# Ternary weights made in three passes on VectorE, GpSimd and ScalarE, instead of two on VectorE

### What does this kernel compute?

```python
x = x + attn(_layernorm(x), Wqkv, Wproj, bproj)   # softmax over the 16 heads of one token
x = x + ffn(_layernorm(x), w_gate, w_up, w_down)

def _weight_quant(w):
    scale = 1.0 / jnp.clip(jnp.mean(jnp.abs(w)), 1e-05)
    wq = jnp.clip(jnp.round(w * scale), -1.0, 1.0) / scale
    return w + jax.lax.stop_gradient(wq - w)

def _act_quant(x):
    scale = 127.0 / jnp.clip(jnp.max(jnp.abs(x), axis=-1, keepdims=True), 1e-05)
    xq = jnp.clip(jnp.round(x * scale), -128.0, 127.0) / scale
    return x + jax.lax.stop_gradient(xq - x)

def _bitlinear(x, w):
    return jnp.einsum('bsi,oi->bso', _act_quant(x), _weight_quant(w))

# ffn:
gate = jax.nn.silu(_bitlinear(x, w_gate))
up = _bitlinear(x, w_up)
return _bitlinear(gate * up, w_down)
```

### What was edited?

The two passes of VectorE on each piece (less than the lower threshold; greater than the upper, minus the first) become three: VectorE clamps the piece to plus or minus the mean, in place; GpSimd multiplies by the reciprocal of the mean and adds a rounding constant, in place; ScalarE subtracts the constant and writes the fp8 piece, one slot later. The sums of a piece are made, on VectorE, behind the clamp of the next one, and its store, on GpSimd, behind the scale pass of the next one. The load that GpSimd issues at piece p is now that of piece p+1, behind the scale pass of p and the conversion of p-1; before, it was that of piece p+2, behind the quantization of p. The slots of the pieces are moved.

```diff
@@ -45,7 +45,7 @@
 TAIL_EV_DVE = (0, 2, 4, 6)
 TAIL_EV_ACT = (1, 3, 5, 7)
 
-QUANT_SLOTS = (1, 4, 6, 8, 10, 12, 13, 15, 16, 18, 19)
+QUANT_SLOTS = (0, 2, 4, 6, 8, 10, 12, 15, 17, 19, 21)
 
 
 def _consts():
@@ -122,6 +122,7 @@
         nthr = e(nc.sbuf_tensor("nthr", [128, 4], F32))
         thr = e(nc.sbuf_tensor("thr", [128, 4], F32))
         wm127 = e(nc.sbuf_tensor("wm127", [128, 4], F32))
+        rscale = e(nc.sbuf_tensor("rscale", [128, 4], F32))
         gam = e(nc.sbuf_tensor("gam", [128, 64], F32))
         agm = e(nc.sbuf_tensor("agm", [128, 8], F32))
         ln2 = e(nc.sbuf_tensor("ln2", [128, 96], F32))
@@ -135,7 +136,7 @@
             "s_stg0", "s_stg1", *[f"s_qo{i}" for i in range(8)], "s_tq", "s_tqd",
             *[f"s_wc{c}" for c in range(8)], *[f"s_rw{i}" for i in range(6)],
             "s_xb", "s_rl0", "s_rl1", "s_out0", "s_out1",
-            "a_abs", "t_sum", "v_scale", "v_q",
+            "a_abs", "t_sum", "v_scale", "v_cl", "g_mg", "a_q",
             "g_zero", "v_st1", "g_rs1", "v_xn", "t_xnT", "a_xnT", "t_qkv", "a_qkv",
             "t_S", "v_s1", "a_exp", "v_pT", "t_Vt", "a_Vt", "t_AV", "a_AV", "u_AV", "t_pj", "v_pe",
             "v_tq", "g_ts", "v_st2", "g_rs", "v_xm", "a_xf", "s_xT0", "s_xT1", "v_xs",
@@ -171,7 +172,6 @@
         pT = [at(f"pT{i}", [128, 512], BF16, 184 * KB + KB * i) for i in range(4)]
         p_sb = at("p_sb", [128, 512], BF16, 188 * KB)
         c_mask = at("c_mask", [128, 512], BF16, 189 * KB)
-        neg8 = at("neg8", [128, D], FP8, 190 * KB)
         stage = [at(f"stage{i}", [128, D], F32, 191 * KB + 4 * KB * i) for i in range(2)]
         q8 = [at(f"q8_{i}", [128, D], FP8, 199 * KB + KB * i) for i in range(8)]
         tq = at("tq", [128, 4 * D], FP8, 207 * KB)
@@ -439,10 +439,16 @@
 
                 g.dma_start(out=stage[n % 2][:], in_=quant_src(n % NQ)).then_inc(SM[f"s_stg{n % 2}"], 16)
 
+            def magic(p):
+
+                st, w = stage[(NQ + p) % 2], quant_matrix(p)
+                g.wait_ge(SM["v_cl"], p + 1)
+                g.tensor_scalar(st[:], st[:], rscale[:, w:w + 1], MAGIC, ALU.mult, ALU.add).then_inc(SM["g_mg"], 1)
+
             def quant_store(p):
                 i, r = p // 6, p % 6
                 m, qd, src = i % 4, i // 4, q8[p % 8]
-                g.wait_ge(SM["v_q"], p + 1)
+                g.wait_ge(SM["a_q"], p + 1)
                 if r in (0, 2, 3):
                     o = (0, 0, 1, 2)[r]
                     g.dma_start(out=wgu_h[2 * qd:2 * qd + 2, :, o, m, :].rearrange("c p f -> p c f"),
@@ -452,8 +458,6 @@
                 if r == 5:
                     g.dma_start(out=wdn_h[1:3, :, i, :].rearrange("o p f -> p o f"),
                                 in_=src[:].rearrange("p (o f) -> p o f", o=2)).then_inc(SM[f"s_qo{p % 8}"], 16)
-                if p + 2 < NQ:
-                    stage_load(NQ + p + 2)
                 if i >= 1:
                     down_sum(i - 1, r)
                 if p == NQ - 1:
@@ -536,16 +540,24 @@
                     if n0 <= it < n1:
                         for p in slot_pieces(it, c, np1, n0, SUM_SLOTS):
                             g.wait_ge(SM["a_abs"], p + 1)
-                            stage_load(p + 2)
+                            if p + 2 < NQ + 2:
+                                stage_load(p + 2)
                     if n1 <= it < nt:
                         for p in slot_pieces(it, c, np2, n1, QUANT_SLOTS):
-                            quant_store(p)
+                            magic(p)
+                            if p >= 1:
+                                g.wait_ge(SM["a_q"], p)
+                                if p + 1 < NQ:
+                                    stage_load(NQ + p + 1)
+                                quant_store(p - 1)
                     if 1 <= it and it + 1 < nt and c == 9:
                         rstd(it + 1)
                     if it == nt - 1 and c == 5:
                         rstd_ffn(0)
                     if it == nt - 1 and c == 14:
                         rstd_ffn(1)
+                    if it == nt - 1 and c == 16:
+                        quant_store(NQ - 1)
                     if it == nt - 1 and c == 23:
                         rstd_ffn(2)
             def load_ring(j, h):
@@ -924,10 +936,24 @@
                 sc.wait_ge(SM[f"s_stg{p % 2}"], 16 * (p // 2 + 1))
                 sc.activation(stage[p % 2][:], stage[p % 2][:], AF.Abs, accum_out=acc_sb[:, sum_column(p):sum_column(p) + 1]).then_inc(SM["a_abs"], 1)
 
+            def to_integer(p):
+
+                st = stage[(NQ + p) % 2]
+                sc.wait_ge(SM["g_mg"], p + 1)
+                if p >= 8:
+                    i8, r8 = (p - 8) // 6, (p - 8) % 6
+                    if has_store(p - 8):
+                        sc.wait_ge(SM[f"s_qo{p % 8}"], 16 * stores_in_slot(p % 8, p))
+                    if r8 < 4:
+                        sc.wait_ge(SM["v_tq"], 4 * i8 + 4)
+                    else:
+                        sc.wait_ge(SM["g_ts"], 4 * i8 + 4)
+                sc.activation(q8[p % 8][:], st[:], AF.Copy, bias=-MAGIC, saturate=False).then_inc(SM["a_q"], 1)
+
             def take_p1(n):
                 if n == 0:
                     sc.wait_ge(SM["t_S"], 2 * nt)
-                    sc.wait_ge(SM["v_q"], NQ)
+                    sc.wait_ge(SM["a_q"], NQ)
                     sc.wait_ge(SM["v_tq"], 64)
                     sc.wait_ge(SM["g_ts"], 64)
                     for s in range(8):
@@ -992,6 +1018,9 @@
                     if n0 <= it < n1:
                         for p in slot_pieces(it, c, np1, n0, SUM_SLOTS):
                             abs_sum(p)
+                    if n1 <= it and c >= 1:
+                        for p in slot_pieces(it, c - 1, np2, n1, QUANT_SLOTS):
+                            to_integer(p)
                     if it == nt - 1 and c == 9:
                         x_round(0)
                     if it == nt - 1 and c == 20:
@@ -1140,8 +1169,9 @@
                 v.drain()
                 TS(wm127[:, 0:3], thr[:, 0:3], 1.0 / (D * FI), 1e-5, ALU.mult, ALU.max)
                 v.drain()
-                TS(thr[:, 0:3], wm127[:, 0:3], 0.5, None, ALU.mult)
-                TS(nthr[:, 0:3], wm127[:, 0:3], -0.5, None, ALU.mult).then_inc(SM["v_scale"], 1)
+                v.reciprocal(rscale[:, 0:3], wm127[:, 0:3])
+                TS(thr[:, 0:3], wm127[:, 0:3], 1.0, None, ALU.mult)
+                TS(nthr[:, 0:3], wm127[:, 0:3], -1.0, None, ALU.mult).then_inc(SM["v_scale"], 1)
                 v.drain()
                 TS(wm127[:, 0:2], wm127[:, 0:2], 1.0 / 127.0, None, ALU.mult)
                 TS(wm127[:, 3:4], wm127[:, 2:3], -1.0, None, ALU.mult)
@@ -1151,23 +1181,16 @@
                 n, w = NQ + p, quant_matrix(p)
                 st = stage[n % 2]
                 v.wait_ge(SM[f"s_stg{n % 2}"], 16 * (n // 2 + 1))
-                TS(neg8[:], st[:], nthr[:, w:w + 1], None, ALU.is_lt, saturate=False)
-                if p >= 8:
-                    i, r = (p - 8) // 6, (p - 8) % 6
-                    if has_store(p - 8):
-                        v.wait_ge(SM[f"s_qo{p % 8}"], 16 * stores_in_slot(p % 8, p))
-                    if r >= 4:
-                        v.wait_ge(SM["g_ts"], 4 * i + 4)
-                v.drain()
-                STT(q8[p % 8][:], st[:], thr[:, w:w + 1], neg8[:], ALU.is_gt, ALU.subtract,
-                    saturate=False).then_inc(SM["v_q"], 1)
-                v.drain()
-                weight_sum(p // 6, p % 6)
+                TS(st[:], st[:], thr[:, w:w + 1], nthr[:, w:w + 1], ALU.min, ALU.max).then_inc(SM["v_cl"], 1)
+                if p >= 1:
+                    weight_sum((p - 1) // 6, (p - 1) % 6)
 
             def weight_sum(i, r):
 
                 u1, g1, u2, g2 = [q8[(6 * i + n) % 8][:] for n in range(4)]
                 t2, t3, t1, nt4 = [tq[:, 1024 * o:1024 * (o + 1)] for o in range(4)]
+                if r >= 2:
+                    v.wait_ge(SM["a_q"], 6 * i + min(r, 3) + 1)
                 if r == 2:
                     if i >= 1:
                         v.wait_ge(SM["s_tq"], 32 * i)
@@ -1357,6 +1380,8 @@
                     if n1 <= it:
                         for p in slot_pieces(it, c, np2, n1, QUANT_SLOTS):
                             quantize(p)
+                    if it == nt - 1 and c == 16:
+                        weight_sum(15, 5)
                     if it == nt - 1 and c == 4:
                         ln_stats(0)
                     if it == nt - 1 and c == 7:
```

### What does the profiler show before the change?

One profiled execution on the slowest core, in us unless ns is written; L12 is line 12 of the kernel. 1 busy time (PEld: TensorE's weight loads), 2 busy tenths in 40 slices (PEclk: granted clock), 3 DMA queues, 4 the chain that ended last, 5 costly groups with the idle time before them and its releaser, 6 DMA issues.

```text
span 3613.7 us, 90468 instructions; the slowest of 8 cores (3574.7 to 3613.7 us)
## 1 busy us (share of the span) xinstructions
PE 3479.1 (96%) x34530; PEld 1950.7 (54%) x34562; DVE 2656.3 (74%) x3511; ACT 1535.5 (42%) x1967; POOL 1145.2 (32%) x1596
## 2 busy tenths in 40 slices
PE   7899999999989999999999999999999999999999
PEld 6677777766767644444444444444444444444444
DVE  3343337887778878788878887788878887888786
ACT  3555554433334343344334433444334433443343
POOL 1111112333333223343334333343334333433341
PEclk9999999999999999999999999999999999999999
DMA  9666665556665767778777887788787777787776
GB/s 213 189 189 189 209 209 173 180 186 187 202 195 180 230 178 174 176 185 190 175 177 185 189 172 173 183 185 184 174 182 182 189 172 183 183 191 170 183 177 196
DMA packets 498022, 672.04 MB, mean 186 GB/s; under 512 B 355712, under 2 KB 355968, under 8 KB 495744
## 3 DMA queue, kind: packets, MB, share of 16 engines
q0 software_dynamic: 105840, 356.60, 37.2%
q1 hardware_dynamic: 391760, 309.66, 35.1%
HBM read 501.49 MB, written 89.13 MB: 163 GB/s over the span
## 4 chain that ended last, share of the span: by engine, by line
PE 81%; DVE 6%; DMA 5%; DVEq 4%; issue 3%; ACT 1%; POOL 0%; SPq 0%; ACTq 0%; POOLq 0%
PE pp L759 40%; PE pp L792 20%; PE pp L626 11%; PE pp L707 5%; DVE q L1162 2%; DVEq L1161 1%; PE pp L628 1%; DMA x_ln<-x 1%; DMA stage<-wdT 1%; PE pp L608 1%; DMA xk<-xnb 1%; DMA stage<-wuT 1%; PE pp L687 1%; DMA wgu<-wgu_scr 1%; DMA stage<-wgT 1%
## 5 line engine op out<-in xcount | busy, mean ns | idle before, releaser
L759 PE MATMUL pp<-wgu,xk 128*128 128x512 fp8e4 x4096 | 946.2, 379 | 3.8 <-ACT T L945 3.0
L556 POOL DMA_DIRECT2D ring<-wdn_scr x860 | 471.0, 548 | 1311.2 <-PE pp L792 1172.7
L792 PE MATMUL pp<-ring,dA 128*128 128x512 fp8e4 x3472 | 836.7, 380 | 1.1 <-DMA ring<-wdn_scr 1.1
L628 PE MATMUL pp<-xn_fm,wqkv_sb 128*64 128x256 bf16 x6144 | 752.9, 279 | 13.8 <-issue 13.8
L626 PE MATMUL pp<-xn_fm,wqkv_sb 128*64 128x256 bf16 x6144 | 752.0, 279 | 13.5 <-issue 7.5
L759 PE MATMUL pp<-wgu,xS 128*128 128x512 fp8e4 x3072 | 714.9, 379 | 5.5 <-DVE T L1238 5.4
L626 PEld LDWEIGHTS pp<-xn_fm,wqkv_sb 128*64 128x64 bf16 x6144 | 657.4, 112 | 68.5 <-issue 46.2
L628 PEld LDWEIGHTS pp<-xn_fm,wqkv_sb 128*64 128x64 bf16 x6144 | 657.5, 112 | 12.4 <-issue 12.4
L759 PEld LDWEIGHTS pp<-wgu,xk 128*128 128x128 f16 x4096 | 399.9, 98 | 488.3 <-issue 9.0
L792 PEld LDWEIGHTS pp<-ring,dA 128*128 128x128 f16 x3472 | 339.9, 98 | 412.0 <-issue 4.2
L759 PEld LDWEIGHTS pp<-wgu,xS 128*128 128x128 f16 x3072 | 299.6, 98 | 370.3 <-issue 16.1
(11 more groups left out here) (122 smaller groups left out, 3335.1 us busy)
## 6 DMA issues: line engine op xcount, KB each, us to landing
ring<-wdn_scr POOLq DMA_DIRECT2D x860, 256.0 KB, 4.4
x_ln<-x SPq DMA_DIRECT2D x64, 512.0 KB, 7.5
stage<-wuT POOLq DMA_DIRECT2D x64, 512.0 KB, 4.7
stage<-wgT POOLq DMA_DIRECT2D x64, 512.0 KB, 5.1
x_res<-x SPq DMA_DIRECT2D x64, 512.0 KB, 10.6
stage<-wdT POOLq DMA_DIRECT2D x64, 512.0 KB, 5.2
xnew_scr<-x_res SPq DMA_DIRECT2D x64, 512.0 KB, 6.2
xnb<-xnew_scr SPq DMA_DIRECT2D x64, 512.0 KB, 4.7
```

Source lines behind the costliest of these rows:

```text
L556: g.dma_start(out=ring[w % 6][:], in_=dn_source(h)).then_inc(SM[f"s_rw{w % 6}"], 16)
L628: ins = t.matmul(bank[64:128, hh * 256:(hh + 1) * 256], w, xf[:, m * 512 + 256:(m + 1) * 512], start=(m == 0), stop=(m == 7))
L759: ins = t.matmul(bank[:, h * 512:(h + 1) * 512], row[:, m * 128:(m + 1) * 128], w[:, m * 512:(m + 1) * 512], start=(m == 0 and i in (0, 1, ...
L792: ins = t.matmul(P[4 + i % 2][:], rows[i][:, m * 128:(m + 1) * 128], wt[:, (m % 4) * 512:(m % 4 + 1) * 512], start=(m == 0 and i in (0, 1, ...
```

### How long did it take before?

| what | value |
|---|---|
| time, median of 3 runs | 3617.49 us (3612.46 to 3909.26) |
| profiled execution: its own time | 3615.22 us |
| profiled execution: span of the slowest core | 3613.7 us |
| TensorE busy | 3479.1 us, 96% of the span |
| VectorE busy | 2656.3 us, 74% |
| ScalarE busy | 1535.5 us, 42% |
| GpSimd busy | 1145.2 us, 32% |
| first and last start of a piece's quantization | 554.4 and 1220.6 us |

### What was predicted before the run?

TensorE was taken to set the pace, with VectorE having slack. The one-piece loop adds 82 us, less 10 for VectorE's relief and some 10 for absorbed lag: about 60 us more, 3678 us, 3610 to 3755 in 8 of 10 cases.

### What happened to the run time?

The edit cost 3.2% of the run time.

The changed kernel took 1.0324 times the time before (95% interval 1.0302 to 1.0345), some 117 us more. Its profiled execution took 3734.94 us, with a span of 3733.4 us, where that of before had a span of 3613.7 us. (In some of the runs of every kernel here the cores of one die, or of both, ran at a lower granted clock; those are left out of the times and ratios, and where a traced execution was one of them, a core of the other die is read.)

A forecast was written before the change was run, and what follows sets the result against it.

The forecast's parts named there:

- The closed loop: Weight staging: GpSimd's load of p+1 waits for scale pass, clamp and load of p; 82 us more over the pieces.
- the 20 us taken off for relief and lag: Subtracted from 82 us: 10 for VectorE's lighter work, some 10 for lag the chain absorbs at its end.
- The loop takes 7.9 us: Per piece: load to landing 5.0 us, clamp 0.87, scale pass 1.38, hand-overs and queueing guessed at 0.65.
- Each us in the loop costs 95 us: Staging: the loop's excess over the old 7.04 us a piece counts 95 times, 82 us in all.
- ScalarE's evacuations wait, and TensorE with them: ScalarE takes pieces in order between evacuations of TensorE's banks, so a slow loop delays both; no separate size.
- The rival, that the loads land in 4 us and the loop closes in 6.9 us: Loads issued ahead of stores land sooner, the loop fits TensorE's pace, only relief shows: 3605 us; no separate chance given.

### Why the prediction pointed the right way and fell short by half

The forecast was about 60 us more, 1.7%, with the greatest chance on a change within 2%; it was 117 us, 3.2%. The closed loop was there as forecast. What failed is the loop's length, put at 7.9 us a piece, which was 8.36 on the core whose trace was read, the slowest, and 8.17 in the mean of the eight cores, and the 20 us taken off for relief and lag, which did not show in the time.

The main cause of the 3.2% is the place of the load. With two staging buffers, GpSimd issued the load of piece p+1 behind the scale pass of piece p, so that one load at a time was in flight, and load, clamp and scale pass formed a closed loop of 8.36 us a piece, where the pieces had come every 7.01 us (8.17 and 6.98 in the mean of the eight cores). Two statements of GpSimd swapped, so that the load goes out as soon as the buffer is free and the scale pass follows, brought the ratio to the kernel before from 1.0324 to 0.9991 (0.9963 to 1.0018), with every new pass in place. The other way round, the late load and the moved slots put into the kernel before, with its two VectorE passes, gave 1.0334 (1.0299 to 1.0369).

- *The late load closes a loop that is slower than TensorE's pace.* Right, and shown both ways by those two runs.
- *The loop takes 7.9 us.* Too short by 0.46 us on the core read, worth 95 x 0.46 = 44 us, and by 0.27 us or 26 us in the mean of the eight. On the core read, in means: the load took 5.5 us from issue to landing for the 5.0 forecast, the clamp 0.81 for 0.87, the scale pass 1.67 for 1.38, the hand-overs 0.4 for 0.65. The 5.0 us was a median, and a closed loop pays for every late load: its 96 landings had a median of 4.7 us, a mean of 5.5 and a longest of 11.2. That the median served as well as it did is luck, for in the kernel before the mean was 6.1 us, and with that the loop would have come to 9.0; the landings became quicker with the change, and no run shows why. The scale pass was priced by a like pass elsewhere in the kernel. It took 1.11 us by itself and 1.94 us where VectorE ran one of its fp8 sums, which the change had put right behind the clamp, beside the pass; that was so in 63 of the 96 pieces.
- *Each us in the loop costs 95 us.* Right, as near as was measured: with the scale pass cut to half its columns its mean fell by 0.45 us, the pace by 0.45 us on the core read (0.36 in the mean of the eight), and the time by 40 us, known to some 15.
- *10 us come back from VectorE's relief, and 10 are absorbed at the end.* Neither showed in the time. With the load put back VectorE was 411 us busy in place of 522, of the 659 us from 545 to 1204, and the time was that of before, within -13 and +7 us. TensorE then waited 4.6 us for the residual add in place of 11.0, so some relief was there, and 13.5 us for ScalarE's evacuations of v and q in place of 1.9; the prediction had set nothing against the relief. No lag was absorbed: from the last piece's start to the end it took 2393 us before and 2402 after (2389.6 and 2391.9 in the mean of the eight). On the cores read, 95 x (8.36 - 7.01) = 128, less 17 for a first piece that starts earlier, plus 9 for that last stretch, are the 120 us between the two spans. In the mean of the eight it is 95 x (8.17 - 6.98) = 113, less 4, plus 2, or 112: the 17 and 9 us are for the most part the choice of the core. So of the 52 us by which 112 exceeds the forecast 60, the pace accounts for 31 and the 20 us taken off for nearly all the rest.
- *ScalarE's evacuations wait, and TensorE with them.* Half of it. TensorE waited 29 us at the q/k/v matmuls and 27 at the transposes of v for ScalarE, and 44 us for VectorE's residual add. In VectorE's order a clamp that had itself waited 2 to 11 us for its load stood shortly before each of the eleven adds that TensorE waited for. In the kernel with the two old passes, the late load and the moved slots, ScalarE makes no pass, and 129 us of waiting came through VectorE. The cost of a late load is paid by whatever stands behind the waiting instruction in its engine's order.
- *The clock* was not in the sum. In the stage TensorE's granted clock was 0.93 in the mean, of the two levels 1.2 and 2.4 GHz, where it had been 0.98, and TensorE had been idle for 141 of 799 us. 42 us of the longer stage are the same matmuls taking longer. The Trainium skill says in "TensorE: Matmul & The Clock Gate", Part 1, that the throttled clock is the default and activity releases it; the trace agrees, with fewer gaps and 0.99 once the load was put back. The 42 us are a part of the longer stage and not on top of it; how far they only fill what would else be waiting is open, as no run held the clock fixed.
- *The rival, that the loads land in 4 us and the loop closes in 6.9 us,* did not happen. The stage's loads did land sooner, in 4.7 us by the median where it had been 5.2 and in 5.5 in the mean for 6.1, but not by enough: the turn took 8.4 us.

### What carries over to other kernels?

When a pass is added between a load and the point that frees its buffer, or a load is moved behind one, write down the chain from one load's issue to the next one's: if it runs through the same piece, the loop's sum times the number of pieces is a floor of the stage, however idle every engine is. Issue a load at the moment its own buffer comes free, ahead of any wait that belongs to another piece; here that was worth 3.3% for two lines. And price such a loop by means, not medians, and each pass with what will run beside it; the landings themselves can change with the order of the loads, as they did here.

### What did the runs show of the hardware?

GpSimd's pass over a 128 x 1024 f32 tile took 1.11 us beside VectorE's batch-norm statistics, and 1.95 us beside VectorE's fp8 tensor_tensor of two SBUF tiles; 63 of the 96 passes ran beside such a tensor_tensor. The timeline of the changed kernel (start us, us), first VectorE, then GpSimd:

```profile
750.57 0.69 DVE L1101 BATCH_NORM_STATS2 ln<-x_ln 128x6 f32<-128x512 f32 x1
...
757.28 1.22 DVE L1197 TENSOR_TENSOR tq<-q,q 128x1024 fp8e4<-128x1024 fp8e4 x1
```

```profile
750.83 1.11 POOL L446 TENSOR_SCALAR stage<-stage,rscale 128x1024 f32<-128x1024 f32 x1 [2.31 <-DVE stage L1184]
...
757.54 1.95 POOL L446 TENSOR_SCALAR stage<-stage,rscale 128x1024 f32<-128x1024 f32 x1 [2.69 <-DVE stage L1184]
```

The Trainium skill states in the "GPSIMD Engine Reference", section 1, that GpSimd's SBUF interfaces are shared with VectorE and contend with instructions with two SBUF inputs; the trace agrees. The delay was 0.83 us for 1024 columns (1.110 to 1.942) and also for 512 (0.683 to 1.515), beside the same VectorE instruction of 1.22 us: it did not grow with the size of GpSimd's pass. That the two contend for SBUF was not taken apart by a run of its own; it is read from these pairs.
